# Gathering a node tile's 17 edge columns in halves of 9 and 8 instead of thirds of 6, 6 and 5

## The diff under test

From the 13th group to the last but one, a group is taken in two halves of 9 and 8 columns that go round three ring buffers of 9 columns each; the first 12 groups and the last one keep their thirds and four buffers of 6. The message and one-hot rings grow from 24 to 27 columns; the halves' buffers lie over those of the thirds. The event list keeps three slots for a group, and the third slot has no gather, sum, turn or add in those groups. GpSimd waits before a half until the last user of its columns is summed. From the fourth half on it waits again before the fourth column, until the half three back is added, and before the seventh, until the half two back is summed. The first targets and offsets of the pieces are laid out by piece and no longer by third (not shown). The area of SBUF that the software DMA path uses is given as 8192 where the kernel before gave nothing.

```diff
 RING = 4
+HALVES = 3
...
+Chunk = namedtuple("Chunk", "slot group q start size quarters buffer at free used arrived")
+
+
+def chunks_of(tiles, group, edge_tiles):
+
+    third, half = -(-group // 3), -(-group // 2)
+    ring = max(RING * third, HALVES * half)
+    plan = []
+    for g in range(tiles):
+        if RAW_GROUPS <= g < tiles - 1:
+            parts = [(q, q * half, min(half, group - q * half)) for q in range(2)]
+        else:
+            parts = [(q, q * third, min(third, group - q * third)) for q in range(3)]
+        for q, start, size in parts:
+            if g * group + start < edge_tiles:
+                plan.append((g, q, start, size))
+    chunks, owner, uses, columns = [], {}, {}, {}
+    raw = 3 * RAW_GROUPS
+    for k, (g, q, start, size) in enumerate(plan):
+        buffer, at = (k % RING, (k % RING) * third) if k < raw else (
+            RING + (k - raw) % HALVES, ((k - raw) % HALVES) * half)
+        free = max((owner[c] for c in range(at, at + size) if c in owner), default=None)
+        owner.update({c: k for c in range(at, at + size)})
+        uses[buffer] = uses.get(buffer, 0) + 1
+        columns[buffer] = columns.get(buffer, 0) + size
+        chunks.append(Chunk(3 * g + q, g, q, start, size, [(size + 3 - h) // 4 for h in range(4)], buffer, at, free,
+                            4 * uses[buffer], 16 * columns[buffer]))
+    return chunks, ring
 
...
-        if t >= 0:
-            events.append(("mm", t))
+        k = chunk_at.get(t)
+        events.append(("slot", t))
+        if k is not None:
+            events.append(("mm", k))
...
-        events.append(("turn", t))
-        events.append(("add", t))
+        if k is not None:
+            events.append(("turn", k))
+            events.append(("add", k))
...
-        msg = sb("msg", [P, RING * SUBS[0], D])
-        onehot = sb("onehot", [P, RING * SUBS[0], QWIN])
+        msg = sb("msg", [P, RCOLS, D])
+        onehot = sb("onehot", [P, RCOLS, QWIN])
...
-        def third(t):
-
-            g, q = divmod(t, 3)
-            return g, q, t % RING, (t % RING) * SUBS[0]
-
-        def arrived(t):
-
-            return 16 * sum(SUBS[k % 3] for k in range(t % RING, t + 1, RING))
-
-        def summed(t):
-            return 4 * (t // RING + 1)
+        def arrived(k):
+
+            return s_msg[CHUNKS[k].buffer], CHUNKS[k].arrived
+
+        def summed(k):
+            return s_mm[CHUNKS[k].buffer], CHUNKS[k].used
+
+        def column(k):
+            return CHUNKS[k].group * G + CHUNKS[k].start
...
-            def gather(t):
-                g, q, u, m = third(t)
-                if t == 0:
+            def gather(k):
+                chunk = CHUNKS[k]
+                if k == 0:
                     pool.wait_ge(s_src[0], 16)
-                if t == 6:
+                if k == 6:
                     pool.wait_ge(s_src[1], 16)
-                if t >= RING:
-                    pool.wait_ge(s_mm[u], summed(t - RING))
-                for j in range(SUBS[q]):
-                    col = g * G + OFF[q] + j
+                if chunk.free is not None:
+                    pool.wait_ge(*summed(chunk.free))
+                for j in range(chunk.size):
+                    if k >= RAW + HALVES and j == 3:
+                        pool.wait_ge(s_added, k - HALVES + 1)
+                    if k >= RAW + HALVES and j == 6:
+                        pool.wait_ge(*summed(k - HALVES + 1))
+                    col = column(k) + j
                     pool.indirect_dma_start(
-                        out=msg[:, m + j, :], out_offset=None, in_=x if t < RAW else ln_dram,
-                        in_offset=bass.IndirectOffsetOnAxis(ap=src_sb[:, col:col + 1], axis=0)).then_inc(s_msg[u], 16)
+                        out=msg[:, chunk.at + j, :], out_offset=None, in_=x if k < RAW else ln_dram,
+                        in_offset=bass.IndirectOffsetOnAxis(ap=src_sb[:, col:col + 1], axis=0)
+                    ).then_inc(s_msg[chunk.buffer], 16)
...
+            for t in range(CHUNKS[-1].slot + 1):
                 if t == RAW:
                     general()
-                gather(t)
+                if t in chunk_at:
+                    gather(chunk_at[t])
...
             def aggregate(t):
-                g, q, u, m = third(t)
+                chunk = CHUNKS[t]
                 if t < RAW:
                     pe.wait_ge(s_norm, t + 1)
                 else:
-                    pe.wait_ge(s_msg[u], arrived(t))
-                if t < 3 or RAW <= t < RAW + 3:
+                    pe.wait_ge(*arrived(t))
+                if t < 3 or RAW <= t < RAW + 2:
                     pe.wait_ge(s_onehot, t + 1)
                 if t >= 2:
                     pe.wait_ge(s_added, t - 1)
-                for i in range(QUARTERS[q][0]):
+                for i in range(chunk.quarters[0]):
                     for h in range(4):
-                        if i < QUARTERS[q][h]:
-                            j = m + QOFF[q][h] - OFF[q] + i
+                        if i < chunk.quarters[h]:
+                            j = chunk.at + quarter(t, h) + i
                             last = nc.tensor.matmul(ps[h * QWIN:(h + 1) * QWIN, t % 2, 0:D], onehot[:, j, :],
-                                                    msg[:, j, :], start=i == 0, stop=i == QUARTERS[q][h] - 1)
-                            if i == QUARTERS[q][h] - 1:
-                                last.then_inc(s_mm[u], 1)
+                                                    msg[:, j, :], start=i == 0, stop=i == chunk.quarters[h] - 1)
+                            if i == chunk.quarters[h] - 1:
+                                last.then_inc(s_mm[chunk.buffer], 1)
...
-                    if not RAW <= t + 3 < RAW + 3:
+                    if t + 3 < RAW:
                         prep(t + 3)
+                    elif t >= RAW:
+                        prep(t + 2)
...
-    nc = bacc.Bacc("TRN2", target_bir_lowering=False, num_devices=1)
+    nc = bacc.Bacc("TRN2", target_bir_lowering=False, num_devices=1, dynamic_dma_scratch_size=8192)
```

More of the change, by code:

```diff
@@ L1 @@
+from collections import namedtuple
 from contextlib import ExitStack
@@ L51, in layout_of @@
     group = -(-edge_tiles // tiles)
[L52 to L55, removed]
+    chunks, ring = chunks_of(tiles, group, edge_tiles)
     columns = -(-(n + TWIN) // GWIN) * GWIN
     queue = -(-(n + PADS) // P) * P
-    return dict(tiles=tiles, group=group, subs=subs, quarters=quarters, columns=columns, queue=queue,
-                real=real)
+    return dict(tiles=tiles, group=group, chunks=chunks, ring=ring, columns=columns, queue=queue,
+                edge_tiles=edge_tiles)
+Chunk = namedtuple("Chunk", "slot group q start size quarters buffer at free used arrived")
[23 more added lines that the diff above has]
+    return chunks, ring
 def visits_after(tiles, experts, n):
@@ L70, in visits_after, with schedule_of @@
     return min(n + 1 - slack, turn + 1 - lag + -(-5 * (n - turn) // 4))
-def schedule_of(tiles, experts, tokens, real):
+def schedule_of(tiles, experts, tokens, chunks):
     thirds = 3 * tiles
-    assert real == thirds - 1
+    real = thirds - 1
+    chunk_at = {chunk.slot: k for k, chunk in enumerate(chunks)}
+    assert real - 1 in chunk_at and thirds - 3 in chunk_at and max(chunk_at) == real - 1
     raw = 3 * RAW_GROUPS
@@ L202, in schedule_of @@
     first, second = queue[0][0], queue[1][0]
-    events += [("mm", real - 1), ("tn", c)]
+    final = len(chunks) - 1
+    events += [("slot", real - 1), ("mm", final), ("tn", c)]
     once("hl", first)
     once("hn", first)
-    events += [("turn", real - 1), ("add", real - 1), ("lg", c)]
+    events += [("turn", final), ("add", final), ("lg", c)]
     once("tf", first)
@@ L267, in gnn_moe_kernel @@
     HALF = FC // 2
-    NT, G, SUBS, NC, QUEUE, QUARTERS, REAL = (sizes[q] for q in (
-        "tiles", "group", "subs", "columns", "queue", "quarters", "real"))
-    T = 3 * NT
+    NT, G, CHUNKS, RCOLS, NC, QUEUE, REAL_COLS = (sizes[q] for q in (
+        "tiles", "group", "chunks", "ring", "columns", "queue", "edge_tiles"))
+    T = len(CHUNKS)
     COLS = NT * G
-    OFF = [0, SUBS[0], SUBS[0] + SUBS[1]]
-    QOFF = [[OFF[q] + sum(QUARTERS[q][:h]) for h in range(4)] for q in range(3)]
+    LONGEST = max(c.size for c in CHUNKS)
     LAST_ROWS = N - (NT - 1) * P
@@ L285, in gnn_moe_kernel @@
     W2 = FC * D + D
-    assert max(V - NT, 0) * D + (V - FULL) * ROW <= RING * SUBS[0] * D
+    assert max(V - NT, 0) * D + (V - FULL) * ROW <= RCOLS * D and G + 3 <= RCOLS
     assert V <= RAW_GROUPS * G and D == 2 * P and E8 == 8 and LAST_ROWS > 0 and NC * KD >= NT * D and V - NT <= G
@@ L397, in gnn_moe_kernel @@
         at += COLS
-        firsts = space[:, at:at + 12 * NT].rearrange("p (q h g) -> p q h g", q=3, h=4)
-        at += 12 * NT
+        firsts = space[:, at:at + 4 * T].rearrange("p (h k) -> p h k", h=4)
+        at += 4 * T
```

(115 more changed lines are left out.)

17 lines of the change are left out of this document (8 added, 9 removed).

## The computation

```python
xn = layernorm(x)
msgs = xn[src] * edge_weight[:, None]            # a gather of 212,500 rows of 1 KB
agg = segment_sum(msgs, dst, 12500)              # dst is sorted
x = x + agg @ W.T + b
h = layernorm(x)
logits = h @ gate_w + gate_b
idx, prob = argmax and top value of softmax(logits)
# each token goes to the queue of its expert (capacity 1.25 * tokens / 8)
y = relu(h @ w1[idx] + b1[idx]) @ w2[idx] + b2[idx]
out = x + y * prob * kept
```

## Baseline

| | |
|---|---|
| time, median of 3 runs | 2411.59 us (2409.98 to 2414.51) |
| the profiled execution's own time | 2413.28 us |
| its span in the trace | 2411.4 us |
| TensorE matmul busy | 1818.3 us, 75% |
| GpSimd busy | 1789.8 us, 74% |
| ScalarE busy | 1088.2 us, 45% |
| VectorE busy | 1084.0 us, 45% |
| chain that ended last | GpSimd 68%, issue 22%, TensorE 7%, VectorE 2%, DMA 1%, ScalarE 1% |
| last gather | starts at 2219.8 us |

### Profiler output for the unedited kernel

One profiled execution on the slowest core, in us unless ns is written; L12 is line 12 of the kernel. 1 busy time (PEld: TensorE's weight loads), 2 busy tenths in 40 slices (PEclk: granted clock), 3 DMA queues, 4 the chain that ended last, 5 costly groups with the idle time before them and its releaser, 6 DMA issues.

```text
span 2411.4 us, 33596 instructions
## 1 busy us (share of the span) xinstructions
PE 1818.3 (75%) x9784; PEld 1180.1 (49%) x9784; DVE 1084.0 (45%) x5802; ACT 1088.2 (45%) x2562; POOL 1789.8 (74%) x1868
## 2 busy tenths in 40 slices
PE   3444566666988887787777777777888878878899
PEld 1212233334655554454454444544555545555698
DVE  8877433334455433434434434334434434344331
ACT  6777333323555544443443434443534444444343
POOL 7777777777777777777777777777777777777465
PEclk9999955556999998888888878888988988988899
DMA  7776333345555554545445454534455355555368
GB/s 241 230 226 200 105 108 111 111 117 189 160 160 158 159 190 116 155 121 184 118 121 185 117 188 119 192 116 155 155 190 158 115 193 158 171 174 189 127 236 322
DMA packets 139629, 394.13 MB, mean 163 GB/s; under 512 B 36117, under 2 KB 62741, under 8 KB 128806
## 3 DMA queue, kind: packets, MB, share of 16 engines
q0 software_dynamic: 89472, 243.63, 33.7%
q1 hardware_dynamic: 46276, 135.53, 16.2%
q10 hardware_dynamic: 3698, 12.80, 1.5%
HBM read 496.09 MB, written 40.76 MB: 223 GB/s over the span
## 4 chain that ended last, share of the span: by engine, by line
POOL 68%; issue 22%; PE 7%; DVE 2%; DMA 1%; ACT 1%; SPq 0%; POOLq 0%; ACTq 0%; DVEq 0%
POOL msg L658 64%; POOL rows_by_expert L684 4%; PE ps L1017 3%; PE ps L1005 3%; DMA msg<-normed,src_sb 0%; DMA hin<-rows_by_expert 0%; PE ps L905 0%; SPq L616 0%; PE ps L979 0%; DVE aggT L1093 0%; DVE aggT L1089 0%; DVE wsl L1186 0%; PE ps L987 0%; ACT hmid L822 0%; PE ps L945 0%
## 5 line engine op out<-in xcount | busy, mean ns | idle before, releaser
L658 POOL DMA_INDIRECT msg<-normed,src_sb x1457 | 1394.6, 957 | 443.9 <-issue 443.9
L905 PE MATMUL ps<-msg,onehot 128*32 128x256 f32 x3322 | 427.7, 499 | 390.0 <-DMA msg<-normed,src_sb 308.8
L1230 DVE TENSOR_TENSOR aggT<-aggT,ps 128x192 f32 x293 | 103.6, 354 | 898.8 <-PE ps L914 892.0
L784 ACT COPY pairs<-ps 128x256 f32<-128x256 f32 x293 | 112.2, 383 | 737.3 <-PE ps L905 727.5
L905 PEld LDWEIGHTS ps<-msg,onehot 128*32 128x32 f32 x3322 | 137.9, 127 | 569.6 <-DMA msg<-normed,src_sb 369.7
L1017 PE MATMUL ps<-wsl,hmid 128*128 128x256 f32 x1680 | 395.9, 390 | 1.8 <-ACT hmid L822 1.8
L987 PE MATMUL ps<-wsl,hTf 128*128 128x512 f32 x680 | 371.3, 697 | 0.0
L1017 PEld LDWEIGHTS ps<-wsl,hmid 128*128 128x128 f32 x1680 | 317.5, 194 | 70.0 <-issue 29.3
L914 PE MATMUL ps<-shift,pairs 128*128 128x96 f32 x1172 | 237.8, 335 | 94.1 <-ACT pairs L784 93.9
L822 ACT ACTIVATE hmid<-ps,wsl 128x128 f32<-128x128 f32 x840 | 229.7, 381 | 119.4 <-PE ps L1005 73.6
L914 PEld LDWEIGHTS ps<-shift,pairs 128*128 128x128 f32 x1172 | 192.0, 232 | 158.9 <-ACT pairs L784 155.1
(11 more groups left out here) (134 smaller groups left out, 2250.5 us busy)
## 6 DMA issues: line engine op xcount, KB each, us to landing
wsl<-in_wsecond SPq DMA_DIRECT2D x105, 1152.0 KB
wsl<-in_wfirst SPq DMA_DIRECT2D x105, 1028.0 KB
msg<-normed,src_sb POOLq DMA_INDIRECT x1457
xrow<-in_x SPq DMA_DIRECT2D x97, 128.0 KB, 2.2
wsl<-in_x SPq DMA_DIRECT2D x24, 512.0 KB, 4.2
normed<-wsl ACTq DMA_DIRECT2D x24, 512.0 KB, 3.1
hin<-rows_by_expert SPq DMA_DIRECT2D x89, 130.0 KB, 2.8
msg<-in_x,src_sb POOLq DMA_INDIRECT x204
```

The costliest lines, as they stand in the source:

```text
L658: pool.indirect_dma_start(out=msg[:, m + j, :], out_offset=None, in_=x if t < RAW else ln_dram, in_offset=bass.IndirectOffsetOnAxis(ap=src ...
L784: nc.scalar.copy(pairs[:, t % 2, :], ps[:, t % 2, 0:D]).then_inc(s_pair, 1)
L905: last = nc.tensor.matmul(ps[h * QWIN:(h + 1) * QWIN, t % 2, 0:D], onehot[:, j, :], msg[:, j, :], start=i == 0, stop=i == QUARTERS[q][h] - 1)
```

## A guess before measuring

GpSimd's issue of gathers was taken to bound the kernel up to 2220 us, then TensorE for about 190 us. Removed turns and new waits counted nothing, fewer slow gathers gained 1 to 2 us: 2410 us, range 2402 to 2419.

## Timing with the edit

New time over old: 1.0045, so close to no change.

The changed kernel took 2425.28 us (median, 2419.43 to 2426.31), the kernel before 2413.13 us on the same chips (2409.98 to 2416.57). The ratio is 1.0045, with a 95% interval of 1.0034 to 1.0056: slower by about 11 us.

The account below looks back on a forecast made before the run.

Parts of the forecast that it names:

- no change as the likeliest case: Whole kernel: time within 0.2% of the kernel before, chance 0.54.
- never lacks work: GpSimd up to the last gather at 2220 us: idles only 0.3 us between gathers, so its issue bounds the kernel.
- the steady part: Gathers up to 2220 us: 1.26 us a column, 957 ns plus 305 ns before the next, ending where they did.
- The row behind it: Profile row cited for GpSimd's idle time between gathers: waits on TensorE of 0.8 us in all.
- The removed turns: 85 turns of 4 matmuls at 335 ns, 114 us of TensorE, said not to set the end.
- fewer slow gathers: Gathers: fewer VectorE instructions may shorten a few slow ones, 16 us in all, 1 to 2 us of it expected.
- The new waits: GpSimd within a half: TensorE may lag about 13 us at the seventh column; met in time, they cost nothing.
- The rival I named: Larger pieces or smaller DMA area cost 0.2 us a group on 85 groups or more, about 2430 us; slower side 0.21.
- the slower side: Whole kernel slower by over 0.2%, chance 0.21.

## Looking back

### Why the prediction was wrong

I forecast 2410 us, 2402 to 2419, with no change as the likeliest case; measured were 2425.28 us, ratio 1.0045.

**The main cause.** About half to two thirds of the loss is the start: the change made it longer, and it is on GpSimd's path. It more than doubles the small matmuls that spread the first targets of the pieces, from 12 to 28, since three kinds of pieces need more strided reads than one. They took 12.07 us instead of 5.41, VectorE reached the first one-hots at 27.92 us instead of 22.80, the first sum came at 37.79 instead of 32.64, and GpSimd, which needs that sum before it can fill the first buffer again, stood 4.6 us at its 24th gather and started it at 40.02 us instead of 34.87. From there on GpSimd issues without a break, so nothing gives the time back: 5.15 us are 0.21%. With 28 such matmuls put into the kernel before, and nothing else, that gather started 5.65 us later and the kernel took 2419.06 us against 2412.99 (ratio 1.0023). With the halves kept, and VectorE's first one-hots waiting only for the 12 matmuls that the first 12 groups need, the kernel took 2418.02 us against 2412.99 (1.0015), and 2416.02 against 2413.02 when it was run again (1.0016). Of the 0.45%, then, 0.21 to 0.30 are the start; by the intervals of the times alone the 0.23 could be 0.14 to 0.32, and the 0.30, a difference of two ratios, is uncertain by about 0.15.

**The step that failed.** I wrote that the kernel is bound by GpSimd from the first gather to the last and "never lacks work", and from there looked at the steady part alone. I had no term for the start. The row behind it, two waits on TensorE with 0.8 us in all, was taken as nothing. It says something else too: at the 24th gather GpSimd already waited for TensorE, 0.49 us including the usual 0.30. The slack there was nil, so every us by which the first sum comes later goes into the time. The full diff showed the work that makes it later: the loop of matmuls over three kinds of pieces in front of everything, and 28 subtractions of VectorE, 3.79 us, for 12, 3.08 us.

**What the matmuls cost.** They are priced by number, and hardly by columns: 24 passes with 98 columns took 5.41 us (225 ns each), 56 passes with 1, 12 or 85 columns 12.07 us (216 ns each), and 56 passes with 98 columns 12.23 us (218 ns each). Each pass has a weight load of 1x128, and the 56 loads take 12.02 us (215 ns each), nearly the whole stretch. The profile gives this stretch a granted clock of 1.00, the 2.4 GHz level, but its pace is that of the 1.2 GHz level. The same four passes of the turn show it: first in the changed kernel at 40.21 us (profile: 1.00), then in the run whose one-hots waited for 12 matmuls only (0.50), then late in the changed kernel (1.00):

```profile
40.21 1.17 PE L963 MATMUL ps<-shift,pairs 128*128 128x96 f32 x4 [0.50 <-ACT pairs L831]
2212.53 1.17 PE L967 MATMUL ps<-shift,pairs 128*128 128x96 f32 x4 [0.57 <-ACT pairs L831]
2229.72 0.66 PE L963 MATMUL ps<-shift,pairs 128*128 128x96 f32 x4
```

So the clock that the profile gives for the start can't be taken as it stands. In the last 119 us of the changed kernel (granted clock 0.99), 488 loads of 128x128 took 56.7 us, 116 ns each. The Trainium skill, "TensorE: Matmul & The Clock Gate", section "LDWEIGHTS (loading the stationary operand)", says that a load's time goes by its columns and that a load with few rows takes as long as a full one. The trace agrees: in the first 60 us of the changed kernel a load with one row lasts 328 ns in the median (they overlap), one with 128 rows 333 ns. Its formula would give an estimate of 128/1.2 = 107 ns, near the 116 ns of the loads at the end and half of the 215 ns at the start; the measurement decides.

**The steady part was right.** The removed turns are off the path: 340 passes of the turn went away and TensorE's busy time fell from 1818.3 to 1769.2 us, with no gain. I had put that removal at 114 us of TensorE; it is 50.9 us by the turn's own rows (237.8 to 186.9). I multiplied by 335 ns a pass, the length of one, although passes overlap: 1172 passes kept TensorE busy for 237.8 us, 203 ns each. And those left took longer, 186.9 us for 832, 225 ns each. Since it is off the path, the error cost nothing in the sum. The gathers kept their pace: 443.9 us of issue in 1457 gathers in both, mean 957 and 958 ns. The 1 to 2 us that I gave the change for fewer slow gathers did not come.

**The new waits were right, as far as runs can tell.** I had computed that TensorE may be about 13 us late when GpSimd reaches the wait before the seventh column of a half, and forecast no stall. In the trace there is none. Without the two waits within a half the kernel took 2422.09 us against 2412.99 (ratio 1.0035, 1.0021 to 1.0048), which overlaps the 1.0034 to 1.0056 with them; it is the trace, more than the times, that says they cost nothing.

**The rival I named was the wrong one.** It had the slower side come from the larger pieces or the smaller DMA area, for 2430 us. The area alone gave 2412.88 us against 2412.99 (0.9999). The time came near, the mechanism did not.

**What stays open.** About 0.15% (3 to 4 us) stays with halves when the start is mended, and of the changed kernel's 0.45%, 0.15 to 0.24 are not traced to any wait. Neither the DMA area nor the start explains it. Traces give a hint, not a proof: the time from the first to the last gather of normalized rows was 1957.9 to 1959.8 us in three runs with thirds and 1959.1 to 1961.0 in four with halves, and from the last gather to the end 189.6 to 191.6 us against 191.5 to 195.4. With the start mended and the last nine groups in thirds again that end was 190.2 us, but the time stayed at 2416.81 us against 2413.02 (1.0016). So it is not the end alone, and single traces differ by as much as what is sought.

### What to carry to other kernels

Before you say that an engine bounds the kernel from the first to the last instruction, find the first wait of that engine on another one: a wait that is even 0.2 us longer than the usual 0.3 means that the slack is nil, and that whatever makes that first result later goes into the time. When a regular layout is split into several kinds of pieces, count the set-up operations, which go by the kinds; small matmuls like these cost by number. Where only some of a table is needed at first, make that part first and the rest under cover of the running engine.

### What was not expected of the hardware

- A stream of float32 matmul passes with one row and 1 to 98 columns cost 216 to 225 ns a pass at the start of these kernels, hardly more for more columns, with a weight load of 215 ns in each.
- At the start the profile gives a granted clock of 1.00 while the four passes of a turn take 1.17 us, as they do in a stretch at 0.50; late in the kernel, at 1.00, they take 0.66 us.
- GpSimd's gather, 946 ns in the median in seven runs, had a median of 949 ns in one run, and 945 ns instead of 940 or 942 as the least in the gathers of its first 12 groups. Over 1661 gathers 3 ns are 5 us, as much as the effects looked for here. Nothing in the trace says why.
- Giving the area of the software DMA path as 8192 did not change the pace of gathers issued every 1.25 us (ratio 0.9999, 0.9990 to 1.0008). The 204 gathers of the first 12 groups had a median of 3.2 us from issue to landing in the kernel after.
